# Two local-attention layers: network columns in 11 pieces instead of 12, roots spread by transposes, four slots of probabilities, new orders

**Profiler page.** One profiled execution on the slowest core, in us unless ns is written; L12 is line 12 of the kernel. 1 busy time (PEld: TensorE's weight loads), 2 busy tenths in 40 slices (PEclk: granted clock), 3 DMA queues, 4 the chain that ended last, 5 costly groups with the idle time before them and its releaser, 6 DMA issues. The chain is left out here.

```text
span 4741.2 us, 92153 instructions
## 1 busy us (share of the span) xinstructions
PE 4448.3 (94%) x32224; PEld 2968.1 (63%) x32224; DVE 3586.0 (76%) x7576; ACT 2997.1 (63%) x6873; POOL 1420.6 (30%) x1940
## 2 busy tenths in 40 slices
PE   8589999999999999699999999999999999999976
PEld 7433443443443433477777777777777777777756
DVE  7488888888888885577777777777777777777736
ACT  3157777777776778366666666665666666666632
POOL 3112222222222122433333334333333333333300
PEclk9789999999999999799999999999999999999999
DMA  8833344433333430200000000010100000000008
GB/s 299 240 45 57 56 90 72 76 59 53 57 64 65 77 65 25 76 23 19 23 15 19 23 19 23 19 50 14 66 20 19 24 19 23 19 23 15 19 13 283
DMA packets 186991, 268.79 MB, mean 57 GB/s; under 512 B 75860, under 2 KB 126764, under 8 KB 179644
## 3 DMA queue, kind: packets, MB, share of 16 engines
q1 hardware_dynamic: 186556, 263.12, 22.5%
HBM read 157.62 MB, written 104.87 MB: 55 GB/s over the span
## 5 line engine op out<-in xcount | busy, mean ns | idle before, releaser
L725 ACT ACTIVATE a_pt<-a_ring 128x512 f32<-128x512 f32 (+3 forms) x2560 | 1180.5, 543 | 438.8 <-PE a_ring L849 421.1
L776 DVE TENSOR_REDUCE a_mx<-a_ring 128x2 f32<-128x1024 f32 (+3 forms) x1079 | 1116.6, 1064 | 244.1 <-PE a_ring L869 118.3
L1136 POOL TENSOR_TENSOR l_rn<-l_ssm,l_half 128x8 f32<-128x8 f32 x256 | 447.8, 1749 | 832.9 <-DVE l_ssm L1386 832.9
L862 PE MATMUL a_ring<-a_ks,a_qs 48*128 48x512 f32 (+3 forms) x2560 | 555.6, 430 | 94.5 <-DMA a_ks<-qk_d 60.9
L849 PE MATMUL a_ring<-a_qs,a_ks 49*128 49x512 f32 (+3 forms) x2560 | 560.2, 445 | 57.9 <-ACT a_pt L725 29.8
L886 PE MATMUL a_ot<-a_pt,a_vt 128*32 128x512 f32 (+3 forms) x5120 | 602.1, 549 | 2.0 <-ACT a_os L731 1.3
L849 PEld LDWEIGHTS a_ring<-a_qs,a_ks 49*128 49x128 f32 x2560 | 248.2, 187 | 464.1 <-ACT a_pt L725 270.8
L1235 ACT ACTIVATE l_pr<-l_pr,l_negm 128x256 f32<-128x256 f32 (+1 forms) x1024 | 501.3, 495 | 7.4 <-DVE l_negm L1438 6.6
L667 POOL TENSOR_TENSOR a_gate<-a_gate 128x1 f32<-128x1 f32 x512 | 99.6, 195 | 1281.4 <-ACT a_pt L725 1271.4
L862 PEld LDWEIGHTS a_ring<-a_ks,a_qs 48*128 48x128 f32 x2560 | 258.1, 191 | 346.2 <-ACT a_pt L725 173.7
L1243 ACT ACTIVATE l_pts<-l_banks 128x512 f32<-128x512 f32 (+1 forms) x512 | 298.6, 583 | 208.7 <-PE l_banks L1705 138.4
(11 more groups left out here) (167 smaller groups left out, 9080.2 us busy)
## 6 DMA issues: line engine op xcount, KB each, us to landing
qk_d<-p_parts SPq DMA_DIRECT2D x16, 2048.0 KB, 10.3
a_qs<-qk_d SPq DMA_DIRECT2D x96, 256.0 KB, 8.3
a_ks<-qk_d SPq DMA_DIRECT2D x96, 256.0 KB, 18.4
l_rot<-rot_s SPq DMA_DIRECT2D x32, 512.0 KB, 4.2
x_d<-l_dx SPq DMA_DIRECT2D x32, 512.0 KB, 2.7
l_xt<-x_d SPq DMA_DIRECT2D x24, 513.0 KB, 5.1
p_x_in<-x SPq DMA_DIRECT2D x16, 512.0 KB, 8.8
x_d<-p_xt SPq DMA_DIRECT2D x16, 512.0 KB, 5.5
```

The source lines that it names most:

```text
L725: act.activation(pt[:, (g * STEPS + s) % NPT, 2 * piece + f, q0:CHUNK], bank("step", g, k, f)[:, q0:CHUNK], ACT.Exp).then_inc(exp_done.sem, 1)
L776: r = dve.tensor_reduce(mx[:, pr, :, t, kc], ring[:, banks[0]:banks[1] + 1, 0:w], AX.X, ALU.max)
L862: mm = pe.matmul(bank("unit", G, n, f)[:, 0:w], qs[rows, v, pr, q0:q0 + P], ks[rows, v, pr, kc * CHUNK:kc * CHUNK + w], start=True, stop=k ...
L1136: pool.tensor_tensor(out=rn[:, a * HEADS:(a + 1) * HEADS], in0=ssm[:, a * HEADS:(a + 1) * HEADS], in1=half[:, 0:HEADS], op=ALU.pow).then_i ...
```

**Starting point.**

| | before |
|---|---|
| time, median of three runs | 4747.14 us (4740.44 to 4750.38) |
| the profiled execution's own time | 4743.15 us |
| its span in the profile | 4741.2 us |
| TensorE busy, matmuls | 4448.3 us (94%) |
| TensorE weight loads | 2968.1 us (63%) |
| VectorE busy | 3586.0 us (76%) |
| ScalarE busy | 2997.1 us (63%) |
| GpSimd busy | 1420.6 us (30%) |
| granted TensorE clock, mean | 0.972 |

**Reference program.**

```python
xn = layernorm(x)
s = causal_attention(xn, Wq, bq, Wk, bk, Wv, bv, Wo, bo)   # 16 heads of 16
def layer(x):                                              # twice
    h = shift_token(x)                  # second half of the features comes from the token before
    q, k, v = split(h @ wqkv)           # 3 x 512
    q, k = rotary(l2norm(q) * q_scale, l2norm(k) * k_scale)
    x = x + local_attention(q, k, v) @ wo
    h = shift_token(x)
    h = (h - mean(h)) / sqrt(var(h) + 1e-5) * lg + lb
    a, g = split(h @ w1 + b1)           # w1: 256 x (2 x 682)
    return x + (a * gelu(g)) @ w2 + b2  # w2: 682 x 256
out = x + s * silu(layer(layer(xn)))
```

**Change tried.** The w1 columns are laid out anew: five full pieces of 128 for a, five for g, and one mixed piece that holds the last 42 columns of a in its first half and the last 42 of g in its second. So there are 11 pieces instead of 12, w2's pieces have 128 rows instead of 114 (the last 42), and the event `net_a` runs five times in a chunk. The roots of the variances are spread over the partitions by `transpose` instead of a matmul with the identity. The transposed probabilities have four slots instead of two. All periods of `layers` (TensorE, VectorE, ScalarE, GpSimd) are written anew. In `attend` the raw weights have two buffers and are loaded one group ahead.

```diff
-MW = -(-HID // MT)
+MB = 2 * MT - 1
+MTAIL = HID - (MT - 1) * P
@@ attend
-        w_raw = sb("w_raw", [P, SEQ])
+        w_raws = sb("w_raws", [P, 2, SEQ])
@@ attend, SyncE: item_in
-                sp.wait_ge(lo_split.sem, lo_split.at(G - 1))
-                sp.wait_ge(parts_out.sem, parts_out.at(G - 1))
+                sp.wait_ge(parts_out.sem, parts_out.at(G - 2))
@@ attend, SyncE: around
-                do("item_out", -1); do("row_out", 3); do("item_in", 0); do("row_out", 4); do("out", 1)
-                do("keep", 0); do("out", 2)
+                do("item_out", -1); do("row_out", 3); do("row_out", 4); do("out", 1)
+                do("keep", 0); do("item_in", 1); do("out", 2)
@@ layers
-        pts = sb("pts", [P, 2, 4, P])
+        PT = 4
+        pts = sb("pts", [P, PT, 4, P])
+        def gate_rows(m):
+            return (slice(0, P), slice(0, P)) if m < MT - 1 else (slice(HALF, HALF + MTAIL), slice(0, MTAIL))
@@ layers, ScalarE: keep_p
-                wait(act, "pv_done", B, i - 1)
+                wait(act, "pv_done", B, i - PT + 1)
@@ layers, VectorE: gated
-                wait(dve, "a_done", B, k + 1)
+                rows = gate_rows(m)[1]
+                if m < MT - 1:
+                    wait(dve, "a_done", B, k // MT * (MT - 1) + m + 1)
@@ layers, TensorE: spread
-                    mm = pe.matmul(net[:, t * P:(t + 1) * P], rstd[:, t:t + 1].broadcast_to([P, P]),
-                                   ident[:, :], start=True, stop=True)
+                    mm = pe.transpose(net[:, t * P:(t + 1) * P], rstd[:, t:t + 1].broadcast_to([P, P]), ident[:, :])
@@ layers, TensorE: the network
-            def widen(k, first, bank):
-                cols = slice(first * MW, (first + 1) * MW)
-                return products(banks[0:MW, bank], [s for j in range(KT) for s in three(
+            def widen(first, bank):
+                cols = slice(first * P, (first + 1) * P)
+                return products(banks[:, bank], [s for j in range(KT) for s in three(
                     w1_hi[:, j, cols], w1_lo[:, j, cols], n_hi[:, j], n_lo[:, j])])
@@ net_g
-                widen(k, MT + m, ag[2 * k % 3]).then_inc(S["g_done"].sem, 1)
+                widen(MT - 1 + m, ag[2 * m % 3]).then_inc(S["g_done"].sem, 1)
@@ net_a
-                c, m = divmod(k, MT)
+                c, m = divmod(k, MT - 1)
-                    wait(pe, "gelu_ready", B, k)
-                widen(k, m, ag[(2 * k + 1) % 3]).then_inc(S["a_done"].sem, 1)
+                    wait(pe, "gelu_ready", B, c * MT + m)
+                widen(m, ag[(2 * m + 1) % 3]).then_inc(S["a_done"].sem, 1)
@@ layers, TensorE: around, the network's part (all other lines are moved too)
-                do("net_g", 6 * c - 12)
-                do("net_a", 6 * c - 12)
...
-                do("net_g", 6 * c - 11)
-                do("net_a", 6 * c - 11)
...
-                do("net_g", 6 * c - 10)
...
-                do("net_g", 6 * c - 9)
-                do("net_a", 6 * c - 10)
-                do("net_a", 6 * c - 9)
...
-                do("net_out", 6 * c - 12)
-                do("net_a", 6 * c - 8)
-                do("net_g", 6 * c - 8)
-                do("net_out", 6 * c - 11)
...
+                do("turn_q", 4 * c + 8)
+                do("net_g", 6 * c + 2)
+                do("net_out", 6 * c)
+                do("net_a", 5 * c + 3)
+                do("net_g", 6 * c + 3)
+                do("net_g", 6 * c + 4)
+                do("net_out", 6 * c + 1)
+                do("net_a", 5 * c + 4)
+                do("net_g", 6 * c + 5)
+                do("net_out", 6 * c + 2)
+                do("net_out", 6 * c + 3)
...
+                do("project", 8 * c + 26)
+                do("net_g", 6 * c + 6)
+                do("net_a", 5 * c + 5)
+                do("net_g", 6 * c + 7)
+                do("net_a", 5 * c + 6)
+                do("project", 8 * c + 27)
+                do("project_v", 4 * c + 12)
+                do("net_a", 5 * c + 7)
```

More of the change, by code:

```diff
@@ L911, in fold @@
                 wait_for_banks(pe, "fold", G, 0)
-                for m in range(2 * MT):
-                    mm = pe.matmul(bank("fold", G, 0)[0:MW, m:m + 1], w_raw[:, m * MW:(m + 1) * MW], lnb[:, l, k:k + 1],
+                for m in range(MB):
+                    mm = pe.matmul(bank("fold", G, 0)[:, m:m + 1], w_raws[:, G % 2, m * P:(m + 1) * P], lnb[:, l, k:k + 1],
                                    start=True, stop=True)
@@ new lines, in around @@
+                do("gelu", 6 * c + 3)
+                do("gelu", 6 * c + 4)
+                do("high_u", 6 * c + 3)
+                do("gelu", 6 * c + 5)
+                do("high_u", 6 * c + 4)
+                do("high_u", 6 * c + 5)
+                do("exps", 16 * c + 24)
+                do("high_q", 4 * c + 8)
+                do("exps", 16 * c + 25)
+                do("keep_p", 16 * c + 24)
+                do("high_k", 4 * c + 8)
+                do("exps", 16 * c + 26)
+                do("keep_p", 16 * c + 25)
@@ new lines, in around @@
+                do("exps", 16 * c + 27)
+                do("keep_p", 16 * c + 26)
+                do("square", 8 * c + 20)
+                do("exps", 16 * c + 28)
+                do("keep_p", 16 * c + 27)
+                do("square", 8 * c + 21)
+                do("exps", 16 * c + 29)
+                do("keep_d", 4 * c + 6)
+                do("keep_v", 4 * c + 9)
+                do("high_q", 4 * c + 9)
+                do("keep_p", 16 * c + 28)
+                do("exps", 16 * c + 30)
@@ new lines, in around @@
+                do("keep_p", 16 * c + 29)
+                do("exps", 16 * c + 31)
+                do("keep_p", 16 * c + 30)
+                do("exps", 16 * c + 32)
+                do("high_o", 4 * c + 6)
+                do("keep_p", 16 * c + 31)
+                do("exps", 16 * c + 33)
+                do("high_k", 4 * c + 9)
+                do("keep_d", 4 * c + 7)
+                do("square", 8 * c + 22)
+                do("high_o", 4 * c + 7)
+                do("keep_p", 16 * c + 32)
@@ new lines, in around @@
+                do("exps", 16 * c + 34)
+                do("keep_v", 4 * c + 10)
+                do("keep_p", 16 * c + 33)
+                do("exps", 16 * c + 35)
+                do("exps", 16 * c + 36)
+                do("square", 8 * c + 23)
+                do("keep_p", 16 * c + 34)
+                do("high_q", 4 * c + 10)
+                do("high_k", 4 * c + 10)
+                do("keep_p", 16 * c + 35)
+                do("exps", 16 * c + 37)
+                do("exps", 16 * c + 38)
@@ new lines, in around @@
+                do("keep_d", 4 * c + 8)
+                do("squares", c + 1)
+                do("load", c + 3)
+                do("keep_p", 16 * c + 36)
+                do("keep_v", 4 * c + 11)
+                do("exps", 16 * c + 39)
+                do("keep_p", 16 * c + 37)
+                do("high_q", 4 * c + 11)
+                do("square", 8 * c + 24)
+                do("high_o", 4 * c + 8)
+                do("keep_p", 16 * c + 38)
+                do("high", 2 * c + 2)
+                do("square", 8 * c + 25)
@@ new lines, in around @@
+                do("gated", 6 * c + 3)
+                do("low_u", 6 * c + 3)
+                do("rotated", 8 * c + 18)
+                do("gated", 6 * c + 4)
+                do("gated", 6 * c + 5)
+                do("low_u", 6 * c + 4)
+                do("low_u", 6 * c + 5)
+                do("maxima", 16 * c + 24)
+                do("maxima", 16 * c + 25)
+                do("normalise", 8 * c + 19)
+                do("part_x2", c)
+                do("low_q", 4 * c + 8)
+                do("maxima", 16 * c + 26)
@@ new lines, in around @@
+                do("low_q", 4 * c + 9)
+                do("normalise", 8 * c + 21)
+                do("low_o", 4 * c + 5)
+                do("maxima", 16 * c + 32)
+                do("divide", 4 * c + 6)
+                do("rotate", 8 * c + 20)
+                do("divisors", 4 * c + 7)
+                do("maxima", 16 * c + 33)
+                do("rotated", 8 * c + 20)
+                do("low_o", 4 * c + 6)
+                do("low_k", 4 * c + 9)
+                do("divide", 4 * c + 7)
@@ new lines, in around @@
+                do("low_q", 4 * c + 10)
+                do("part_x1", 2 * c + 3)
+                do("rotate", 8 * c + 22)
+                do("low_k", 4 * c + 10)
+                do("normalise", 8 * c + 23)
+                do("maxima", 16 * c + 38)
+                do("centre", c + 1)
+                do("rotated", 8 * c + 22)
+                do("rotate", 8 * c + 23)
+                do("rotated", 8 * c + 23)
+                do("maxima", 16 * c + 39)
+                do("divide", 4 * c + 8)
@@ new lines, in around @@
+                do("variance", c + 1)
+                do("low_q", 4 * c + 11)
+                do("sums", 8 * c + 24)
+                do("divisors", 4 * c + 9)
+                do("scale", 2 * c + 2)
```

(46 more changed lines are left out.)

467 lines of the change are left out of this document (159 added, 308 removed).

**Forecast.** The prediction took TensorE to bound the layers. From 4747 us it took 93 (77 for the w1 piece, 16 for the spread) and added some 5 for the orders: about 4659 us, range 4625 to 4705.

**Outcome.** Faster: a run takes 1.3% less time than it did.

| | before | after |
|---|---|---|
| time, median of four runs | 4748.76 us (4740.44 to 4753.58) | 4687.20 us (4683.54 to 4690.96) |
| the profiled execution: time, span | 4743.15, 4741.2 us | 4683.54, 4681.6 us |
| TensorE busy | 4448.3 us | 4380.3 us |
| matmuls recorded | 32224 | 31896 |

The ratio is 0.9871, with a 95% interval of 0.9858 to 0.9884: 61.6 us faster, where 88 were forecast (4747 to 4659). On another chip the same kernel gave 0.9875 [0.9860, 0.9891].

What follows compares the result with a forecast made beforehand.

Steps and rivals of the forecast that it cites:

- TensorE bounds the layers, so its work sets the time: In the layers, TensorE is the limit, busy 392.81 and 399.85 of 400 us; VectorE and ScalarE have room.
- The dropped piece is 6 x 399 ns a chunk, 77 us: In the layers' 32 chunks, one w1 piece fewer saves six matmuls, 2.39 us each time, 77 us in all.
- The spread by transposes saves 0.5 us a chunk, 16 us: In each chunk, four blocks of the roots' spread take 152 ns instead of 278, saving 16 us in all.
- A wider piece costs nothing: In w1's matmuls, pieces 128 columns wide instead of 114 add nothing, since time goes by the 512 moving columns.
- New orders can only cost, since TensorE hardly idles: In the layers, new orders can give back little and cost a few us, some 5 in the sum.
- Slots and raw loads give nothing: Probability slots can give back little; earlier weight loads in the attention stage give nothing, as no TensorE wait was seen.
- The way to the other side, waits of 2.9 us for the normalised input: In the layers, two such TensorE waits a chunk would add 186 us, giving 4840 us; slower had chance 0.07.

**Why the prediction was right in direction, and two of its terms wrong.**

The forecast was 4659 us, from 77 us for the w1 piece, 16 us for the spread, and some 5 us lost to the new orders. Measured were 4687.2 us, 61.6 us less than before (ratio 0.9871, 95% interval 0.9858 to 0.9884). The main cause of the gain is less work on TensorE, which limits the layers, and an order with fewer of the changes at which it loses time: a chunk of 512 tokens (its median) takes 79.67 us instead of 82.04, 0.88 us of it from the piece of w1 that is no longer multiplied, 0.47 from the spread and 1.02 from the new orders. That the time came within 28 us of the forecast is in part luck: its two wrong terms ran against each other.

- *TensorE bounds the layers, so its work sets the time.* Right. With one piece multiplied twice, six matmuls more in a chunk, a chunk took 1.45 us more, all of what the six cost by their starts (6 x 0.233 = 1.40). By the whole time it was 32 us, with the intervals 22 to 42, where 45 would be the full price.

- *The dropped piece is 6 x 399 ns a chunk, 77 us.* This step failed. 395 to 407 ns is the duration of one matmul, and each starts 233 ns after the one before, so 0.16 us of it lies under the next. The price is 1.40 us a chunk, 45 us. The warning was in the page of before: in the middle of the layers TensorE took 2765 matmuls in 400 us, 145 ns each, while the costliest groups show 275 to 400 ns each; and from 2560 to 4650 us the groups' busy times add up to 3185 us, where the engine was busy for 2046. Moreover, of the 1.40 us only 0.88 were saved by the 11 pieces alone (28 us by the chunk's period; the whole time fell by 39 us, ratio 0.9919 [0.9906, 0.9931], and the difference of the two is not explained). With the old orders TensorE then waited at the scores, 0.43 us a chunk, for VectorE's last product of a and gate.

- *The spread by transposes saves 0.5 us a chunk, 16 us.* Right by the period: alone it gave 0.47 us a chunk, 15 us. Two passes of 112 ns became one of 109, 0.115 us four times a chunk. The forecast subtracted busy times that hold the overlap too, 278 and 152 ns; it came out because the overlap was about the same in both. The whole time fell by 25 us (ratio 0.9948 [0.9935, 0.9960]), more than the periods explain.

- *A wider piece costs nothing.* Right: 394 to 407 ns before, 396 to 404 after, with the same 233 ns between starts.

- *New orders can only cost, since TensorE hardly idles.* This step failed too. With everything of the change but the orders, the median chunk took 80.69 us, 1.02 more than with them; the kernel took 4711.5 against 4761.8 us before, ratio 0.9907 [0.9894, 0.9919]. In 31 chunks together the orders give 22.7 us. They take back 11 at the start, where the first chunk's mean comes 125.0 us after the first projection instead of 113.6, and give 5.5 at the end; the two profiled executions differ by 19.8 us. What they save is not idle time in the profile. Between products of half width (64 columns), the scores and full-width matmuls TensorE starts late, and that gap lies under the modelled end of the instruction ahead, so it counts as busy. By the starts in the traces such a change costs 0.14 to 0.16 us where products or transposes follow and 0.19 to 0.21 us where scores or matmuls of 512 columns follow. The old order has 30 changes a chunk, 5.16 us, and the new one 25, 4.21 us: 0.95 us less. Two kernels with the same six added transposes in a chunk, once between products and once beside transposes, bear it out: 82.48 and 79.99 us a chunk, 2.49 us for 12 changes, of which some 0.87 us is that the inserted transposes also keep two heads' products from running side by side. That 0.95 comes so near to 1.02 is partly luck: with the old orders TensorE also waited 0.43 us for the scores, and inside the groups the new order waits more.

- *Fewer changes are not enough.* With the products grouped in fours in the old order (21 changes) a chunk took 82.32 us, against 80.69 without the grouping, and TensorE waited 1.5 us a chunk at four places where it had not. With the last pairs of products joined in the new order (23 changes) it took 80.47 against 79.67. There TensorE waited for ScalarE's copy out of the single bank of transposed probabilities, 0.75 us a chunk, which the moved products had covered. The new order is good because it has fewer changes and still leaves other work between the blocks of those transposes.

- *Slots and raw loads give nothing.* By themselves, right: all but the orders came out at exactly the pieces' and the spread's part of the period, and with the raw loads put back the kernel took 4684.7 us against 4747.5 before, ratio 0.9861 [0.9840, 0.9883]. But the slots are not idle in the change: with three of them the new order deadlocks; as read in the program, a wait for the fourth unit's copy stands ahead of the first unit's product. So the four slots pay through the orders that they allow.

- *The way to the other side, waits of 2.9 us for the normalised input.* Such waits did appear, 20 instead of 2, but of 0.4 us on average, 8.5 us in all.

The piece was priced 49 us too high by the periods, the orders some 25 us too low. What stays open is how much of the new orders' gain comes from the changes alone, because no experiment moved them without moving waits, and why the whole times of the two single changes fell by some 10 us more than their periods.

**What to carry to other kernels.**

Price a matmul by the distance between starts in a timeline (or the length of a busy window divided by its matmuls), never by its duration or a group's busy time; sum the groups and compare with the engine's busy time before relying on them. An engine that is 100% busy can still be made faster by its order: count the changes between tiled and full-width matmuls, at 0.14 to 0.21 us each here, but move work together only where what it hid, a copy out of a single bank, is hidden by something else. When instructions are inserted to price something, look what they separate: here they also parted products that ran side by side. Where a kernel is periodic, compare the periods of single profiles: they told 0.1 us in 80, when whole times scattered by 10 us in 4700. But add up all chunks too, since a median leaves out those that differ: 1.02 us in the median chunk was 0.73 us over 31.

**What the runs showed of the hardware.**

A change of TensorE between 64-column products and full-width transposes delays the first start behind it (202 to 203 ns instead of 102 or 109) and the next one (by 51 to 56 ns), 0.14 to 0.16 us together. Twelve added changes, which also parted products of two heads, cost 2.49 us. Passes of products in the two column halves started 7 ns apart, and the next pair 102 ns later; a pass without a partner took 109 ns. Plain float32 matmuls of 128 columns with the identity ran as two passes 112 ns apart, transposes of the same shape as one of 109 ns. Six added transposes that make no change cost only 0.32 us a chunk instead of 0.65: the starts at the normalised input came 0.32 us sooner, and the waits for it fell from 19 (5.6 us) to 2 (0.4 us) between 2560 and 4500 us.
